# Another interleaving of the first three tiles' work in a state-space and quantised-FFN layer

### Which function is being tuned?

```python
# layer 0: x = x + attn(layernorm(x)), then x = x + ffn(layernorm(x))
u   = rmsnorm(x, ssm_norm_w)
Bu  = u @ B_w.T                       # 1024 -> 256
h_t = sigmoid(log_lambda) * h_(t-1) + Bu_t
x   = x + h @ C_w.T + D_skip * u      # y
z   = rmsnorm(x, ffn_norm_w)
x   = x + (silu(z @ w1.T) * (z @ w3.T)) @ w2.T    # w1, w3: 1024 -> 2736
# second stage, weights quantised to -1, 0, 1, activations to 8 bits
h   = gelu(bitlinear(x, w1, b1))      # 1024 -> 4096
out = bitlinear(h, w2, b2)            # 4096 -> 1024
```

### What does the change do?

`FIRST` alternates from column block 13 of tile 0 on, instead of 16. Tile 1's steps between tile 0's blocks come one to two blocks sooner, on TensorE, VectorE and ScalarE alike, and VectorE's two `skip_x` of tile 1 stand together behind both `add_y`. The four parts of tile 0's down projection stand behind tile 0's last block and tile 1's blocks 10, 13 and 16, instead of tile 1's blocks 8, 11, 14 and 17. In tile 1's down projection, tile 2's `turn_u` stands ahead of the third half and `bu(2)` ahead of the fourth, instead of one half later each. The number of instructions stays.

```diff
@@ -262,10 +262,11 @@
 
     SKIP = ((P2_FIRST, 2), (P2_FIRST, 6))
 
-    FIRST = [(0, fs) for fs in range(16)]
-    for fs in range(16, NF):
-        FIRST += [(1, fs - 16), (0, fs)]
-    FIRST += [(1, fs) for fs in range(6, NF)]
+    AHEAD = 13
+    FIRST = [(0, fs) for fs in range(AHEAD)]
+    for fs in range(AHEAD, NF):
+        FIRST += [(1, fs - AHEAD), (0, fs)]
+    FIRST += [(1, fs) for fs in range(NF - AHEAD, NF)]
 
     def index(t, fs):
         return FIRST.index((t, fs)) if t < 2 else NF * t + fs
@@ -724,14 +725,14 @@
             if t == 0:
                 if fs in (0, 1):
                     u(1, fs)
-                if fs == 6:
+                if fs == 4:
                     hs(1)
-                if fs in (9, 10):
-                    square(1, fs - 9)
-                if fs == 14:
+                if fs in (7, 8):
+                    square(1, fs - 7)
+                if fs == 12:
                     copy_z(1, 0)
-            elif fs in (19, 21):
-                centre(0, (fs - 19) // 2)
+            elif fs in (18, 20):
+                centre(0, (fs - 18) // 2)
         for b in range(2):
             u(2, b)
         for b in range(2):
@@ -930,28 +931,28 @@
             turn_z(0, b)
 
 
-        part = {6: (0, 6), 9: (6, 12), 12: (12, 17), 15: (17, 22)}
+        part = {8: (0, 6), 10: (6, 12), 13: (12, 17), 16: (17, 22)}
         for t, fs in FIRST:
             gate_val(t, fs)
             if t == 0:
                 if fs in (1, 2):
                     turn_u(1, fs - 1)
-                if fs == 4:
+                if fs == 3:
                     bu(1)
-                if fs in (7, 8):
-                    y(1, fs - 7)
-                if fs in (12, 13):
-                    turn_z(1, fs - 12)
-            elif fs - 2 in part:
-                for k in range(*part[fs - 2]):
+                if fs in (5, 6):
+                    y(1, fs - 5)
+                if fs in (10, 11):
+                    turn_z(1, fs - 10)
+            if (t, fs) == (0, NF - 1) or t and fs in part and fs > 8:
+                for k in range(*part[fs if t else 8]):
                     down_0(k)
         for h in range(2):
             down(1, 0, h)
+        for b in range(2):
+            turn_u(2, b)
         down(1, 1, 0)
-        for b in range(2):
-            turn_u(2, b)
+        bu(2)
         down(1, 1, 1)
-        bu(2)
         for b in range(2):
             y(2, b)
         for b in range(2):
@@ -1215,18 +1216,20 @@
                 if fs in (2, 3):
                     skip_1(1, fs - 2)
                     skip_2(1, fs - 2)
-                if fs == 5:
+                if fs == 4:
                     scan(1)
-                if fs in (8, 9):
-                    add_y(1, fs - 8)
-                    skip_x(1, fs - 8)
-                if fs in (11, 12):
-                    norm_z(1, fs - 11)
-                if fs == 14:
+                if fs in (6, 7):
+                    add_y(1, fs - 6)
+                if fs == 8:
+                    for b in range(2):
+                        skip_x(1, b)
+                if fs in (9, 10):
+                    norm_z(1, fs - 9)
+                if fs == 12:
                     copy_z(1)
-            elif fs in (17, 18):
-                add_out(0, fs - 17)
-                stats_out(0, fs - 17)
+            elif fs in (16, 17):
+                add_out(0, fs - 16)
+                stats_out(0, fs - 16)
         for b in range(2):
             stats(2, b)
         for b in range(2):
```

More of the change, by code:

```diff
@@ L949, in pe_prog @@
             down(1, 0, h)
-        down(1, 1, 0)
         for b in range(2):
             turn_u(2, b)
+        down(1, 1, 0)
+        bu(2)
         down(1, 1, 1)
-        bu(2)
         for b in range(2):
```

### Where does the old version spend its time?

One profiled execution on the slowest core, in us unless ns is written; L12 is line 12 of the kernel. 1 busy time (PEld: TensorE's weight loads), 2 busy tenths in 40 slices (PEclk: granted clock), 3 DMA queues, 4 the chain that ended last, 5 costly groups with the idle time before them and its releaser, 6 DMA issues.

```text
span 1989.1 us, 36857 instructions; the slowest of 8 cores (1977.1 to 1989.1 us)
## 1 busy us (share of the span) xinstructions
PE 1915.3 (96%) x11906; PEld 1142.6 (57%) x11906; DVE 1307.4 (66%) x1950; ACT 735.1 (37%) x1590; POOL 462.7 (23%) x931
## 2 busy tenths in 40 slices
PE   3897999999999999999999899999999999999999
PEld 2774776678766776678665344444444444444444
DVE  4416645556877777777875876767667676676763
ACT  2212656563223322233321533444334443344431
POOL 2002212113444444344445111110111101111010
PEclk8998999999999999999999999999999999999999
DMA  9942667552443244324337644444444444444432
GB/s 199 169 83 88 172 171 197 154 173 92 121 120 99 80 128 120 111 75 127 120 107 216 185 98 104 105 105 96 88 96 96 104 104 80 96 96 104 95 71 75
DMA packets 411966, 234.97 MB, mean 118 GB/s; under 512 B 354304, under 2 KB 355328, under 8 KB 410368
## 3 DMA queue, kind: packets, MB, share of 16 engines
q1 hardware_dynamic: 375872, 135.35, 27.1%
q0 software_dynamic: 17472, 63.72, 13.3%
q10 hardware_dynamic: 18432, 33.56, 6.0%
HBM read 157.82 MB, written 50.33 MB: 105 GB/s over the span
## 4 chain that ended last, share of the span: by engine, by line
PE 81%; DMA 5%; DVE 5%; issue 4%; POOL 2%; ACT 1%; SPq 1%; DVEq 0%; ACTq 0%; POOLq 0%
PE psG L860 24%; PE psO L1010 22%; PE psG L995 15%; PE psO L872 10%; PE psBU L995 5%; DMA w<-w13T 2%; PE psO L829 1%; PE psBU L811 1%; DMA f1h<-TO 1%; SPq L304 1%; DMA B2T<-b 1%; PE psO L914 1%; DVE SM L1127 1%; PE psO L881 1%; DVE X L1118 1%
## 5 line engine op out<-in xcount | busy, mean ns | idle before, releaser
L860 PE MATMUL psG<-ZT,w 128*128 128x256 bf16 x5040 | 578.4, 275 | 18.7 <-DVE GV L1110 11.3
L860 PEld LDWEIGHTS psG<-ZT,w 128*128 128x128 bf16 x5040 | 491.7, 99 | 96.7 <-issue 31.0
L1010 PE MATMUL psO<-f2q,HQT 128*128 128x512 fp8e4 x2048 | 446.9, 379 | 0.0
L995 PE MATMUL psG<-f1q,X 128*128 128x512 fp8e4 x1536 | 343.9, 380 | 2.3 <-DVE PRE L1331 2.2
L1010 PEld LDWEIGHTS psO<-f2q,HQT 128*128 128x128 bf16 x2048 | 200.6, 98 | 241.4
L784 ACT ACTIVATE H<-PRE 128x512 f16<-128x512 f32 x256 | 160.9, 629 | 461.9 <-DVE PRE L1331 457.7
L670 ACT ACTIVATE GS<-psG 128x256 bf16<-128x256 f32 x352 | 133.6, 381 | 418.7 <-PE psG L860 410.6
L872 PE MATMUL psO<-w2sb,GV 128*128 128x512 bf16 x1256 | 285.4, 380 | 0.0
L995 PEld LDWEIGHTS psG<-f1q,X 128*128 128x128 bf16 x1536 | 150.4, 98 | 185.9 <-issue 6.8
L1110 DVE TENSOR_TENSOR GV<-GS,psG 128x256 bf16<-128x256 bf16 x336 | 140.0, 417 | 160.4 <-ACT GS L670 149.9
L872 PEld LDWEIGHTS psO<-w2sb,GV 128*128 128x128 bf16 x1256 | 119.7, 98 | 160.1 <-issue 32.0
(11 more groups left out here) (112 smaller groups left out, 1728.3 us busy)
## 6 DMA issues: line engine op xcount, KB each, us to landing
HQT<-HB SPq DMA_DIRECT2D x512, 64.0 KB, 2.1
X<-x SPq DMA_DIRECT2D x32, 512.0 KB, 4.5
xoh<-X SPq DMA_DIRECT2D x32, 512.0 KB, 4.8
TQ<-f1T ACTq DMA_DIRECT2D x64, 256.0 KB, 3.8
TQ<-f2T ACTq DMA_DIRECT2D x64, 256.0 KB, 3.5
TQ<-f1T POOLq DMA_DIRECT2D x64, 256.0 KB, 3.9
TQ<-f2T POOLq DMA_DIRECT2D x64, 256.0 KB, 3.7
XO<-xoh SPq DMA_DIRECT2D x32, 512.0 KB, 3.4
```

Of the source, the lines that this page charges most:

```text
L860: mm = e.matmul(psG[n % 3][0:fsz, k * TT:(k + 1) * TT], w13[:, at:at + fsz], zt(t)[:, c, :], start=(c == 0), stop=(c == NC - 1))
L995: mm = e.matmul(PS6[n % 4][:], XQT[i % 2][:, c // 2, :, c % 2], f1q[:, c, g * 512:(g + 1) * 512], start=(c == 0), stop=(c == NC - 1))
L1010: mm = e.matmul(PS7[i % 2][h], HQT[i % 3][:, fc // 2, :, fc % 2], f2q[:, fc, h * 512:(h + 1) * 512], start=(fc == 0), stop=(fc == F2 // 12 ...
```

### How fast was the old version?

| | |
|---|---|
| time, median of 3 runs | 1995.33 us (1993.21 to 1996.87) |
| profiled execution: time, span of its slowest core | 1990.63 us, 1989.1 us |
| spans of the eight cores in it | 1977.1 to 1989.1 us |
| TensorE matmuls, busy | 1915.3 us (96%) |
| VectorE, ScalarE, GpSimd busy | 66%, 37%, 23% |
| share of the chain of waits: TensorE, DMA, VectorE | 81%, 5%, 5% |
| granted TensorE clock of the slowest core, mean | 0.990 |

### What was predicted before the run?

TensorE, busy for 96% of the span, was taken to bound the kernel, so only its idle time in the first 195 us could be won: 1995.33 - 1.8 - 3.0 = 1990.5 us, range 1986.5 to 1995.5 us.

### Did it help?

The edit hardly moved the run time (-0.27%).

The changed kernel takes 1988.12 us (median of 10 runs), beside 1995.25 us (10 runs) for the kernel before. The ratio is 0.9973, with a 95% interval of 0.9963 to 0.9983: faster by 3.4 to 7.4 us. Runs in which a whole die was throttled are left out of the ratio; without them the medians are 1988.10 and 1994.66 us. The profiled execution took 1987.72 us, with a span of 1986.2 us on its slowest core, again core 3.

What follows compares the result with a forecast made beforehand.

Steps and rivals of the forecast that it cites:

- the third tile's start: Second tile's down projection: transposes and Bu one half projection sooner hide scan and copy, removing TensorE's 2.99 us idle; 3.0 us.
- the size of the first term: TensorE's 4.09 us idle before the first tile's block 13: 2.6 us fillable at most, 1.8 us taken.
- The wait for weights: Before the first tile's block 13: second tile's transpose and one block fill TensorE's idle time; 1.8 us gained.
- The parts of the first down projection: Parts come about one block earlier: no gain themselves, but the third tile's input loads sooner, so its transpose need not wait.
- All behind is merely shifted: Everything behind the third tile's start only moves in time; the change adds and removes no work.
- The way to a slower kernel: Second weights' transfers meet other traffic; one more wait like 8.69 us at 268.37 us gives 1999.2 us; slower: chance 0.07.

### Why was the prediction right?

The gain is 7.1 us between the medians and 5.4 us by the ratio of 0.9973. Its main part is TensorE's wait for the third tile's scan, 2.99 us on core 3, which is gone: the stretch that holds it became 3.01 us shorter on average over the cores. Another 1.4 to 1.9 us lie in the stretch ahead of it, from the first tile's first column block to the second tile's down projection. There TensorE waits as long as before, and its matmuls run at a higher mean clock. The forecast was 1990.5 us, faster by 4.8 us. The total and the third tile's start came as forecast, for the reason that was given; the size of the first term was met by luck.

- **The wait for weights, 1.8 us forecast.** The claim was that a transpose and a block of the second tile fit into the wait for the first tile's block 13, 2.6 us at most, but that the copies of the transposed tile come about 1 us late. By these numbers nothing should have been gained. The new order puts the second tile's block ahead of block 13, so to fill the wait the copies would have to end a block's 1.75 us ahead of 79.83 us. With the copies 1 us behind it, block 13 starts 1.0 + 1.75 = 2.7 us later than before, against 2.6 us of work taken out from behind it. Nor did TensorE's waits shrink: on core 3 that first block of the second tile started 36.54 us after the first tile's first block, as late as block 13 did before (36.64 us). The mean wait for weights fell from 4.35 us to 0.22 us per core, but waits for the second tile's own copies and scan came in its place (on core 3 1.98, 1.60 and 1.58 us), and all waits of the stretch together are 6.01 us before and 6.14 us after.
- **What made that stretch shorter: the clock.** The stretch is 110.28 us before and 108.91 us after. Without the waits it is 104.27 and 102.77 us, for the same matmuls. From 75 to 95 us the granted clock averaged below 1.00 on six of eight cores before and on two after. On the two cores that kept 1.00 before, the stretch took 108.42 and 108.26 us then, no more than the 108.43 us of most cores after. Over more executions it is 111.04 us on average over 32 cores of four kernels with the old order and 109.12 us over 16 cores of two kernels with the new one; of these 1.92 us, 0.47 us are waits and 1.45 us matmul time. With the column blocks alone changed the kernel took 0.12% less (0.02 to 0.22%). Why the clock falls on fewer cores is not shown. No wait in the stretch is longer than 1.98 us in the new order, and in the kernel before seven of eight cores had one of 2.3 to 4.1 us. But core 5 had one of 2.42 us before and kept its clock, and two cores of the changed kernel had a lower clock behind one of 1.98 us.
- **The third tile's start, 3.0 us forecast.** The claim was that VectorE's work ahead of the scan begins with the transposes of u, so that moving both transposes and Bu one half projection ahead hides scan and copy under it. Measured: 25.61 us become 22.60 us between the down projection and y, 3.01 us. Before, VectorE stood idle for 3.14 us until the transposes were done. With Bu alone moved, and the transposes left, nothing was gained there (25.62 us), and the scan still started right behind VectorE's addition: the transposes have to move, and Bu with them, as in its old place it ended only 0.6 us ahead of the scan. VectorE's work did not move by all of the transposes' 4.95 us: on core 3 the scan came 3.2 us sooner (23.21 us and then 19.99 us behind the start of the down projection), since VectorE now waits 1.60 and 1.12 us for GpSimd's results. It sufficed, with 0.3 us to spare.
- **The parts of the first down projection, nothing by themselves, but the third tile's input sooner.** It held, and the parts are needed: with the transposes and Bu moved and the parts left late, TensorE stood 0.76 us still for u on core 3, and the stretch shrank to 24.21 us only. With the parts sooner and the old column blocks the load of that input was issued 1.75 us sooner, measured from the down projection on core 3; the stretch was 22.57 us, and the kernel took 0.18% less (0.05 to 0.30%).
- **What was left out: the clock, at y too.** "All behind is merely shifted" was not quite true. Before, after TensorE's idle 2.99 us, y's eight matmuls ran with a mean granted clock of 0.66 over 5 us on core 3 and took 3.31 us. In the changed kernel they follow without that wait at 1.00. In the mean over the cores the path from y to the third tile's first block is 0.46 us shorter.
- **The way to a slower kernel, a second long wait in the transfers of the later weights.** It did not happen. Between 190 and 420 us TensorE had a wait of over 2 us on three cores before (2.91 to 3.01 us) and on one after (2.06 us). The median of the eight cores from the third tile's first block to the end was 1791.9 us before and 1793.1 us after, and 1795 to 1799 us in the profiled executions of the experiments: it moves by several microseconds from one execution to the next, for the same instructions.

The terms measured in the profiled executions, 1.37 + 3.01 + 0.46 = 4.8 us, or 1.92 + 3.01 + 0.46 = 5.4 us with the average over more cores, agree with the ratio's 5.4 us. What lies between that and the 7.1 us of the medians is within the interval (3.4 to 7.4 us) and is not explained further.

### What carries over to other kernels?

Work that is to fill a wait for a load has to be over when the load lands: its input must be there one such piece of work sooner, and that is read from the chain that feeds it (here the copy of z on VectorE, which was done only when the load had landed). Otherwise one wait is exchanged for another. When a stretch becomes shorter, split it into the engine's waits and the rest before the cause is named: here the waits for weights were gone, but all waits together were not less, and the time lay in the matmuls. When moving a matmul sooner does not help, look at the queue of the engine that consumes its result: the scan was held by VectorE's own earlier work, and the transpose that released that work had to move too. Parts of one change can depend on each other: the third tile's part needed the earlier parts to bring its full 3 us, so a part tried alone may look worthless.

### What did the runs show of the hardware?

The clock's cost appears in the rows themselves. Before, y's last rows were these:

```profile
181.90 1.06 PE L829 MATMUL psG<-cwsb,HSB 128*128 128x512 bf16 x2
182.76 1.06 PE L829 MATMUL psBU<-cwsb,HSB 128*128 128x512 bf16 x2
```

Two matmuls of 512 columns of y started 0.86 us after the two ahead of them (182.76 - 181.90 us), 430 ns each; with Bu alone moved it was 0.43 us (181.91 - 181.48 us), 215 ns each, though the stretch held the same instructions. The Trainium skill, "TensorE: Matmul & The Clock Gate", section "Wait — 56ns, not 53.3ns?", gives 426.7 and 215.7 ns for 512 columns at the two levels; these rows agree.

The same idle time does not always cost the clock: with the column blocks alone moved, cores 0 and 2 both waited 1.98 us at the same place, and core 2 went on at 1.00 while core 0 had 0.75 from 80 to 85 us and needed 1.7 us more for two blocks. In the changed kernel core 3 lost as much: its two blocks behind the wait took from 80.87 to 86.03 us, 5.16 us, where on core 4, which kept 1.00, they took 3.49 us.
